# Score masks as two 64-row products behind the value chunks, in a six-layer local-attention kernel

**Profiler page.** The page is one execution under the profiler, slowest core; times in us unless marked ns, Lnnn a source line. Parts: engine busy times, 40 slices in busy tenths (PEclk is TensorE's granted clock), DMA queues, the critical chain, the costliest instruction groups (busy, mean ns, idle before and its releaser), DMA issues. The chain is left out here.

```text
span 3266.1 us, 154583 instructions
## 1 busy us (share of the span) xinstructions
PE 3181.2 (97%) x63464; PEld 2373.5 (73%) x63464; DVE 2751.1 (84%) x6950; ACT 2456.6 (75%) x3760; POOL 2226.2 (68%) x1453
## 2 busy tenths in 40 slices
PE   7999999999999999999999999999999999999998
PEld 3777777777777777777777777777777777777776
DVE  6888888888888888889999888888888888888885
ACT  3777777777777777777777777777777777777775
POOL 5666666666666666667887766666666666666663
PEclk8999999999999999999999999999999999999999
DMA  4111111111111111111111111111111111111111
GB/s 130 49 50 48 48 49 43 49 47 50 47 51 47 50 48 50 47 49 51 44 51 43 50 52 48 50 47 51 47 50 48 47 50 43 48 47 50 51 54 39
DMA packets 198869, 164.28 MB, mean 50 GB/s; under 512 B 139667, under 2 KB 172567, under 8 KB 198551
## 3 DMA queue, kind: packets, MB, share of 16 engines
q1 hardware_dynamic: 193943, 157.05, 17.7%
q10 hardware_dynamic: 4608, 3.34, 0.3%
HBM read 33.38 MB, written 1.05 MB: 11 GB/s over the span
## 5 line engine op out<-in xcount | busy, mean ns | idle before, releaser
L1097 POOL TENSOR_TENSOR rot<-rot,swp 128x1024 f32<-128x1024 f32 x384 | 906.8, 2362 | 140.7 <-DVE rot L891 140.7
L510 PE MATMUL proj<-wq,xsT 128*128 (+1 forms) x1536 | 772.3, 624 | 40.8 <-issue 29.8
L703 ACT ACTIVATE sq<-proj 128x512 f32<-128x512 f32 x768 | 437.7, 596 | 448.8 <-PE proj L510 436.7
L1106 POOL TENSOR_TENSOR rot<-rot,rn 128x1024 f32<-128x1024 f32 x384 | 724.2, 1907 | 0.0
L1087 POOL TENSOR_TENSOR rt<-rt,half 128x1 f32<-128x1 f32 x192 | 105.4, 549 | 704.5 <-DVE rt L961 704.5
L885 DVE TENSOR_TENSOR swp<-proj,tab 128x512 f32<-128x512 f32 x768 | 523.1, 681 | 10.0 <-ACT sq L703 9.3
L1015 DVE SCALAR_TENSOR_TENSOR hT<-proj,cols,fg 114x128 f32<-114x128 f32 (+1 forms) x576 | 166.7, 344 | 422.0 <-ACT fg L769 418.1
L891 DVE TENSOR_TENSOR rot<-proj,tab 128x512 f32<-128x512 f32 x768 | 517.4, 674 | 0.6 <-PE tps L521 0.6
L521 PEld LDWEIGHTS tps<-idf,rot 128*128 128x128 f32 x3072 | 360.0, 141 | 205.0 <-issue 202.1
L1091 POOL TENSOR_TENSOR prob<-prob,rr 128x1024 f32<-128x1024 f32 x192 | 365.4, 1903 | 175.3 <-DVE rr L973 175.3
L510 PEld LDWEIGHTS proj<-wq,xsT 128*128 128x128 f32 x1536 | 259.6, 190 | 272.0 <-issue 215.5
(11 more groups left out here) (99 smaller groups left out, 5833.5 us busy)
## 6 DMA issues: line engine op xcount, KB each, us to landing
vb<-va SPq DMA_DIRECT2D x192, 384.0 KB, 3.5
vb<-va SPq DMA_DIRECT2D x192, 128.0 KB, 3.4
wq<-in_L_ffn_Wqkv SPq DMA_DIRECT2D x95, 192.0 KB, 2.6
xs<-Z SPq DMA_DIRECT2D x384, 32.0 KB, 2.2
xs<-Z SPq DMA_DIRECT2D x384, 28.0 KB, 2.0
xs<-Z SPq DMA_DIRECT2D x384, 3.8 KB, 2.0
xs<-Z SPq DMA_DIRECT2D x384, 0.2 KB, 1.7
wo<-in_L_ffn_Wo SPq DMA_DIRECT2D x94, 64.0 KB, 2.2
```

The source lines that it names most:

```text
L510: mm(proj[:, c % 2, :], xsT[:, k.parity(L_QKV), :], wq2[:, bass.ds(w + c * 512, 512)], start=True, stop=True).then_inc(p_qkv[c], 1)
L703: fn(sq[:, c * 512:(c + 1) * 512], proj[:, c % 2, :], ACT.Square).then_inc(a_sq[c], 1)
L1097: g_.tensor_tensor(r, r, swp[:, g * INNER:(g + 1) * INNER], ALU.add).then_inc(g_add[g], 1)
L1106: g_.tensor_tensor(r, r, rn[:, g * HEADS:(g + 1) * HEADS].unsqueeze(2) .to_broadcast([P, HEADS, DH]), ALU.mult).then_inc(g_nm[g], 1)
```

**Old kernel.**

| What | Value |
|---|---|
| Measured time | 3271.0 us, median of 3 (3269.25 to 3271.45) |
| Profiled execution, its own time | 3267.87 us |
| Its span | 3266.1 us |
| TensorE busy (matmuls) | 3181.2 us, 97% |
| VectorE busy | 2751.1 us, 84% |
| ScalarE busy | 2456.6 us, 75% |
| GpSimd busy | 2226.2 us, 68% |
| Granted TensorE clock, 60 to 3200 us | 1.00 |
| Projection products (L510) of three tiles start at | 1013.01, 1029.53, 1046.08 us |
| Value products (L516) of three tiles start at | 1007.48, 1023.92, 1040.56 us |
| Copy to oT (L725) and the first sum of squares (L978) of one tile start at | 1018.79 (lasts 1.02) and 1019.65 us |

**Task.**

```python
# attention: 16 heads of 64, windows of 32 rows that look at themselves and the window before
q, k, v = split(shift_tokens(x) @ Wqkv)              # 128 -> 3 * 1024
q, k = l2norm(q) * q_scale, l2norm(k) * k_scale      # then rotary factors on both
sim = einsum('bhwie,bhwje->bhwij', bq, bk2) * 8.0    # 32 x 64 for each window
sim = where((i < j) | (i > j + 32) | (j == -1), -max, sim)
x = (softmax(sim) @ bv2) @ Wo + x
# feed-forward
xn = layernorm(shift_tokens(x))
a, gate = split(xn @ W1 + b1)                        # 128 -> 2 * 341
x = a * gelu(gate) @ W2 + b2 + x
```

**Change tried.** The two mask products become a function of their own, `masks`, and each uses only 64 rows of the array: rows 0 to 63 for the first bank, rows 64 to 127 for the second. Their stationary operand is a new constant, `spread`, in place of the identity: its two 64-row halves are alike in form, and each brings every one of its 64 mask rows to two of the 128 output rows. They are issued behind the value chunks, together with the waits that stood before the scores, and the next step's wait for projection weights is placed in front of them in the loops. The norm scratch moves from `sps` to bank 1 of `ops`, so its first sum now waits for the copy to `oT` (`a_oT`), and attention waits for the norms of the tile before. The second feed-forward product moves to bank 0 of `ops`, and in the queue from behind the transposes of the probabilities to before the output projection.

```diff
             def idle(n):
 
                 for _ in range(n):
-                    mm(ops[:, 1, 0:3 * P], hT[:, 0, :], hT[:, :, :].rearrange("p c n -> p (c n)"), start=True, stop=True,
+                    mm(ops[:, 0, 0:3 * P], hT[:, 0, :], hT[:, :, :].rearrange("p c n -> p (c n)"), start=True, stop=True,
                        skip_group_check=True)
 
+            def masks(k):
+                first = k.off("first", L_S, lambda u: ((POS - 1 - u % POS) // (POS - 1)) * 512)
+                for ty, at in ((0, bass.ds(first, 512)), (1, slice(0, 512))):
+                    rows = slice(ty * DH, (ty + 1) * DH)
+                    mm(sps[:, ty, :], idb[rows, :], mask[rows, at], start=True, stop=False, skip_group_check=True)
+
             def scores(k):
-                first = k.off("first", L_S, lambda u: ((POS - 1 - u % POS) // (POS - 1)) * 512)
                 par = k.parity(L_S)
-                for ty in range(2):
-                    m = mask[:, bass.ds(first, 512)] if ty == 0 else mask[:, 0:512]
-                    mm(sps[:, ty, :], idb[:, :], m, start=True, stop=False, skip_group_check=True)
...
                     if k.reg is None and k.s == L_QKV:
                         pe.wait_ge(d_wq0, 16)
-                    else:
+                    elif k.reg is None:
                         weights(k, L_QKV, d_wq, Q_CHUNKS)
...
                     k.wait(v_z, L_F2 + 1, base=TILES)
+                    k.wait(v_rs, L_QKV + 1, per=RS_STEPS)
...
+                if k.on(L_F2):
+                    if k.reg is None and k.s == L_F2:
+                        pe.wait_ge(d_late, 16 * len(late_consts))
+                    k.wait(v_h, L_F2)
+                    k.wait(a_oT, L_AV)
...
+                    at = k.layer(L_F2, 3 * P)
+                    for c in range(3):
+                        last = mm(ops[:, 0, P:2 * P], hT[0:FC, c, :], w2[0:FC, bass.ds(at + c * P, P)],
+                                  start=(c == 0), stop=(c == 2))
+                    last.then_inc(p_f2, 1)
                 if k.on(L_WO):
                     weights(k, L_WO, d_wo, CHUNKS)
...
-                if k.on(L_F2):
...
-                        last = mm(ops[:, 1, 3 * P:4 * P], hT[0:FC, c, :], w2[0:FC, bass.ds(at + c * P, P)],
-                                  start=(c == 0), stop=(c == 2))
-                    last.then_inc(p_f2, 1)
...
                     k.wait(v_ab[2], L_QKV)
                     values(k, 0)
+                if k.on(L_S):
+                    k.wait(v_sub, L_S + 1)
+                    k.wait(a_qT, L_S)
+                    k.wait(a_kT, L_S)
+                    if k.parity(L_S) == 0:
+                        k.wait_even(a_car, L_S)
+                    k.wait(a_xnT, L_F)
+                    if k.reg is None and k.s == L_S:
+                        pe.wait_ge(s_idb, 1)
+                        pe.wait_ge(s_mask, 1)
+                    if k.reg is not None:
+                        weights(Step(pe, k.reg, k.s + 1, k.memo), L_QKV, d_wq, Q_CHUNKS)
+                    masks(k)
...
-                    k.wait(v_sub, L_S + 1)
-                    k.wait(v_rs, L_QKV, per=RS_STEPS)
-                    k.wait(a_qT, L_S)
-                    k.wait(a_kT, L_S)
-                    if k.parity(L_S) == 0:
-                        k.wait_even(a_car, L_S)
-                    if k.reg is None and k.s == L_S:
-                        pe.wait_ge(s_idb, 1)
-                        pe.wait_ge(s_mask, 1)
                     scores(k)
...
-            xsq, rsq, usq = [sps[:, 0, 2 * HEADS * n:2 * HEADS * (n + 1)] for n in range(3)]
+            xsq, rsq, usq = [ops[:, 1, 2 * HEADS * n:2 * HEADS * (n + 1)] for n in range(3)]
...
                 if k.on(L_QKV):
                     k.wait(a_sq[0], L_QKV)
-                    k.wait(v_sub, L_S + 1)
+                    k.wait(a_oT, L_AV)
                     k.wait(v_rs, L_QKV + 1, per=RS_STEPS)
...
                     k.wait(p_f2, L_F2)
+                    k.wait(p_wo, L_WO)
                     k.wait(d_xs2, L_F2 - 1, per=64)
                     zs = Z[:, bass.ds(k.slot(L_F2), P)]
-                    v.tensor_tensor(zs, zs, ops[:, 1, 3 * P:4 * P], ALU.add).then_inc(v_z, 1)
+                    v.tensor_tensor(zs, zs, ops[:, 0, P:2 * P], ALU.add).then_inc(v_z, 1)
...
-    first = np.where(g == 0, usual & (j >= WIN), usual)
+    first = np.where((g == 0) & low, usual & (j >= WIN), usual)
...
+    spread = ((i == i.T) & (g == (row // (2 * WIN))[None, :])).astype(f)
```

More of the change, by code:

```diff
@@ L59, in macaron @@
 def macaron(nc, x_in, w_in, w_out, b_out, w_qkv, q_scale, k_scale, w_o,
-            w_1, w_2, b_2, c_cols, c_rope, c_mask, c_ident, out):
+            w_1, w_2, b_2, c_cols, c_rope, c_mask, c_ident, c_spread, out):
     with ExitStack() as ctx:
@@ L618, in body @@
                     transpose_rot(1, p_kT)
+                if k.on(L_F2):
[3 more added lines that the diff above has]
+                    k.wait(a_oT, L_AV)
+                    if k.mid(M_IN) is not None:
+                        k.wait_mid(m_xT, M_IN)
+                        mm(ops[:, 0, 2 * P:3 * P], winT[:, :], mx_t[:, :], start=True, stop=True, skip_group_check=True)
+                    if k.mid(M_OUT) is not None:
+                        k.wait_mid(m_y, M_OUT)
+                        mm(ops[:, 0, 3 * P:4 * P], ys[:, k.mid(M_OUT) % 2, :], woutT[:, :], start=True, stop=True,
+                           skip_group_check=True)
+                    at = k.layer(L_F2, 3 * P)
[3 more added lines that the diff above has]
+                    last.then_inc(p_f2, 1)
                 if k.on(L_WO):
@@ L784, in between @@
                     act.dma_start(prob[:, :, :, :].rearrange("p a b c -> p (a b c)"), c_mask).then_inc(d_mask, 16)
+                    act.dma_start(oT[:, 0, :], c_spread).then_inc(d_mask, 16)
                     act.dma_start(xb[:, X_NEXT:, :], x_tiles[:, X_NEXT:, :]).then_inc(d_x[2], 16)
@@ L788, in between @@
                 elif s == 1:
-                    act.wait_ge(d_mask, 16)
+                    act.wait_ge(d_mask, 32)
+                    cp(idb[:, :], oT[:, 0, :]).then_inc(s_idb, 1)
                     cp(mask[:, :], prob[:, :, :, :].rearrange("p a b c -> p (a b c)")).then_inc(s_mask, 1)
@@ L798, in _ @@
                 act.dma_start(dst, src).then_inc(d_tab[0], 16)
-            act.wait_ge(d_id, 16)
-            cp(idb[:, :], idf[:, :]).then_inc(s_idb, 1)
             act.wait_ge(c_zero, 1)
@@ L901, in middle @@
                 if t is not None:
-                    k.wait(p_f2, L_F2)
+                    k.wait(p_wo, L_WO)
                     k.wait_mid(m_bo, M_OUT)
-                    v.tensor_tensor(xb[:, t, :], xb[:, t, :], ops[:, 1, P:2 * P], ALU.add).then_inc(m_x2, 1)
+                    v.tensor_tensor(xb[:, t, :], xb[:, t, :], ops[:, 0, 3 * P:4 * P], ALU.add).then_inc(m_x2, 1)
                 t = k.mid(M_IN)
                 if t is not None:
-                    k.wait(p_f2, L_F2)
-                    v.tensor_scalar(mbh[:, :], ops[:, 1, 0:P], cols[:, RAW_C:RAW_C + 1], cols[:, RAW_C + 2:RAW_C + 3],
+                    k.wait(p_wo, L_WO)
+                    v.tensor_scalar(mbh[:, :], ops[:, 0, 2 * P:3 * P], cols[:, RAW_C:RAW_C + 1], cols[:, RAW_C + 2:RAW_C + 3],
                                     ALU.add, ALU.mult).then_inc(m_bh, 1)
@@ L1214, in _constants @@
     row = np.arange(P)
-    i, g = (row % WIN)[:, None], (row // (2 * WIN))[:, None]
+    i, g, low = (row % WIN)[:, None], (row % (2 * WIN) // WIN)[:, None], (row < 2 * WIN)[:, None]
     j = (np.arange(512) % (2 * WIN))[None, :]
     usual = ((j < WIN) & (j >= i)) | ((j >= WIN) & (j - WIN <= i))
-    first = np.where(g == 0, usual & (j >= WIN), usual)
+    first = np.where((g == 0) & low, usual & (j >= WIN), usual)
     mask = np.concatenate([np.where(m, 0.0, NEG) for m in (usual, first)], 1).astype(f)
-    return {"rope": rope, "mask": mask, "ident": np.eye(P, dtype=f)}
+    spread = ((i == i.T) & (g == (row // (2 * WIN))[None, :])).astype(f)
+    return {"rope": rope, "mask": mask, "ident": np.eye(P, dtype=f), "spread": spread}
 def kernel(**inputs):
```

**Effect.** The edit hardly moved the run time (-0.2%).

The changed kernel takes 3263.05 us (median of 19 runs, 3259.46 to 3266.24), the kernel before in the same jobs 3269.25 us (19 runs, 3266.74 to 3271.9). The ratio is 0.998, 95% interval 0.9974 to 0.9987. The profiled execution took 3262.02 us with a span of 3260.2 us at a granted clock of 0.995, as before.

What follows compares the result with a forecast made beforehand. TensorE's queue was taken to bound the tile until the next chain binds: 0.4 to 0.45 us saved, limited by slack to 0.2 us a tile, 192 x 0.2 = 38 us, giving 3232 us, range 3203 to 3262.

Steps and rivals of the forecast that it cites:

- what leaves TensorE's queue counts until another chain binds: Rolled loop: TensorE is busy for nearly all of a tile's 16.5 us, so work taken off its queue shortens the tile.
- What the change takes off TensorE: TensorE's queue, per tile: mask products, hidden products and one wait fewer before the projection, together 0.4 to 0.45 us.
- the masks: Two mask products on TensorE: 0.52 us falls to one product's time if both 64-row halves run together, about 0.25 us.
- the hidden products: TensorE's hidden products, 1.44 us: about 0.15 us of waiting for ScalarE's last value copy, now filled by the masks.
- the scores with the idle time behind them: TensorE in front of the projection: one wait fewer there gives perhaps 0.05 us; 0.21 us of idle time stood there.
- The slack of the loop through value chunk 0: VectorE from hT to the rotation, value chunk 0, copy, table load, gelu: only 0.2 to 0.25 us can be gained.
- The wait for the copy to oT: VectorE's square sums now wait for this copy; 0.15 us beyond the slack gives 3300 us; slower side 0.07.
- The later copy of the transposed probabilities: ScalarE's prob copy starts later, behind the second product's 0.67 us, and uses up the 0.8 us gap there.

**Why the prediction was wrong.**

The forecast was 3232 us, from 0.2 us a tile over 192 tiles; measured were 3263.05 us against 3269.25 us, and per tile of the rolled loops nothing (16.54 us before, 16.55 us after).

**The cause of the measured outcome.** In the loops the change took 0.09 us a tile from one loop of waits and put 0.09 us into another. VectorE's own loop (hT, then without a break to the rotation that frees value chunk 0, then that product, its copy, a table load and gelu, then hT again) takes 16.45 us when nothing else holds it up: that is what the kernel before measured with its mask products cut from 512 columns to 64. In the kernel before, TensorE's way over the scores and the projection to the squares held it up by 0.09 us: VectorE's first rotation product started 0.09 us behind the end of the squares, 3.43 us after hT, and at 3.37 us once TensorE was earlier. The change removed that, but it also moved the norm scratch and so made VectorE's first sum of squares wait for ScalarE's copy to oT. In every tile looked at the sum started 0.09 us behind the end of that copy, at 7.33 us after hT instead of 7.30 us, and it took 1.23 us instead of 1.17 us. With the masks cut in the changed kernel as well, so that the copy comes 0.07 us earlier, the sum started at 7.30 us, took 1.17 us in the tiles in which the copy ended 0.15 us or more ahead, and the tile took 16.47 us, 3251.6 us in all. The 6 us that were gained came from the unrolled middle alone, 481.7 us to 474.6 us for 28 tiles. With the masks and their waits put back in front of the scores, and everything else of the change kept, those tiles took 481.9 us.

**That what leaves TensorE's queue counts until another chain binds: true, but for 0.09 us only.** 0.37 us less mask work in the kernel before brought 0.09 us. VectorE's loop lay just below: a first sum shorter by 0.53 us, on VectorE, brought 0.02 to 0.05 us by itself, and the same short sum in the changed kernel took the tile to 16.46 us. The busy share of 97% hid this: after the change the value products showed 33 us more busy time for the same work, since a matmul that waits is drawn as a long one. The Trainium skill says in "Perfetto Trace Analysis", Identifying the Most-Contended Engine, that the matmul busy share is not a good measure of how close a kernel is to its limit; this trace agrees, 98% busy with about 0.4 us of waiting inside the four products of each tile's value chunks (2.19 us until the next product starts, 1.80 us before, medians).

**What the change takes off TensorE: real, but smaller than forecast and made up otherwise.** 0.4 to 0.45 us were forecast. In medians over 24 tiles the masks gave 0.20 us (0.25 us forecast), the hidden products 0.07 us (0.15 us; twelve products at a sixth of 0.67 us take 1.34 us and not 1.3, so the rows themselves gave 0.10 us), and the scores with the idle time behind them 0.15 us (0.05 us). Two pieces got longer, which the forecast didn't have: value chunk 0 until the product behind it by 0.11 us, and the small transpose behind the masks by 0.05 us. From the start of the releasing rotation to the start of the projection it was 5.61 us before and 5.31 us after, 0.29 us less. That the two 64-row halves run side by side holds: they start 0.004 us apart, and a second pair added 0.22 us.

**The slack of the loop through value chunk 0, 0.2 to 0.25 us: the term that was mis-sized.** It was 0.09 us in all, 16.54 us less the 16.45 us of VectorE's own loop. I took the start of chunk 0 as the middle of a row that covers both chunks, and the wait's own delay as nothing. The row that can be trusted is the consumer's: ScalarE's copy started 2.00 us after the rotation's start before the change and 1.98 us after it, when TensorE certainly waited. There was 0.02 us of slack at that point; the rest stood at the first rotation product.

**The wait for the copy to oT: named as the danger, but left out of the sum.** It cost 0.09 us a tile, all that the change had gained. The prediction asked for it to exceed the slack before it counted, and took the copy's end at 1019.81 us against the sum's start at 1019.65 us. TensorE's earlier projection did bring the copy forward, by 0.28 us relative to hT (7.52 to 7.24 us), but the sum can start only 0.09 us behind its end, and that was still 0.03 us too late. Any time added to TensorE's way now comes through it in full: with the masks issued twice (0.22 us more) the tile took 16.76 us and the kernel 3293.43 us.

**The later copy of the transposed probabilities: harmless here, with under 0.1 us to spare.** It ended 0.31 us later after hT (12.15 to 12.46 us), and the copy of value chunk 0 still started at 13.66 us, since it waits for TensorE. But the masks now wait for xnT, the instruction behind that copy, and started 0.73 us after its end, where 0.65 us is the least that any run shows. With the first sum cut to half its columns in the changed kernel these 0.65 us were reached in tile after tile, and this way, with TensorE's queue, held the tile at 16.46 us.

**The unrolled middle was not looked at.** It has its own limit: TensorE stops inside the 128 score instructions, 10.6 us in all between 1480 and 1980 us before, 2.5 us after. Freed time on TensorE doesn't help there: with the masks cut in the kernel before the stops grew to 15.5 us and the 28 tiles took 482.4 us. What counts is that the waits and masks stand behind the value chunks and no longer directly in front of the scores. Why that shortens the stops is not shown: no run separates the waits from the mask products.

**What to carry to other kernels.**

Before time taken off an engine is counted, list every loop of waits that runs through more than one engine, add each up from starts of the consumers, and compare the lengths: here three loops lay within 0.1 us of each other at 16.5 us, so 0.3 us saved in one could bring no more than 0.09 us. A buffer that is moved to free one engine brings the new bank's reader into the loop of the engine that writes it; look up when that reader ends relative to the writer, and count the wait even if the reader ends a tenth of a microsecond ahead. A start that follows the end of another engine's instruction at the same distance tile after tile is a wait, though the profile shows no idle time in front of it. A long run of short instructions in unrolled code wants a look of its own, as its stops need not move with the work in front of it.

**What the runs showed that was not expected.**

- A wait can show in the profile without any idle time. In the changed kernel the sum of 1024 columns started 0.09 us behind the end of the copy that it waits for, took 1.23 us instead of 1.17 us, and ended 1.32 us behind the copy in each of 24 tiles. With the masks issued twice, where the profile names the copy as releaser, the three numbers were the same.
- TensorE's stops in the unrolled part come at fixed places of its instructions (95 instructions into the same tile's scores, whether the stop is 1.33 or 2.28 us long). Counting weight loads, matmuls and waits in the trace, 2048 instructions lie between one stop and the next (for instance from 1790.11 to 1840.72 us and on to 1891.21 us before), or 768 and then 1280, which are 2048 together; with the masks cut the counts are the same. That points at how instructions reach TensorE and not at its data, but no run shows it directly. In the rolled loops the scores mostly ran through, with a stop only at a few seams (1.25 us ahead of 896.71 us before).
- A stop can cost more than its length. With the masks cut in the kernel before, TensorE stood still inside the scores for 2.05 and 1.96 us, and right behind each of these stops the granted clock was 0.5 (1.2 GHz) for 3.4 us: four projection products took 3.43 us instead of 1.98 us. Not every stop of that length had one: with the masks and their waits put back in front of the scores, a stop of 1.70 us was followed by such a stretch and one of 1.92 us was not.
- With the norm scratch in SBUF instead of PSUM, and without the wait for the copy to oT, two small VectorE instructions of each tile were held until the GpSimd instruction beside them ended: 2.25 us and 1.04 us instead of 0.18 and 0.19 us, the tile took 17.29 us and the kernel 3481.26 us. The Trainium skill says in "SBUF — State Buffer", Who interferes with whom, that a VectorE instruction with two SBUF inputs contends with a GpSimd instruction that reads SBUF, that one in a two-port mode contends with GpSimd too, and that whichever issues second is blocked until the first is done; the ends agree to 0.05 us here. The scratch in PSUM is what keeps these instructions short.
